# Diagonal score strips that skip columns above the diagonal, with every second tile's strips reversed

## The edit

Strip j of a diagonal unit leaves out its first 32 x j columns, where every query precedes every key of the strip. In odd key tiles the strips are turned over: strip j holds keys of the block 3 - j, so that it leaves out 32 x (3 - j) columns, and V of each such tile is laid out in the same order of keys. What is left out holds older values in PSUM, so `probs` of an odd tile is multiplied as int32 by a table of 0 and 1, loaded once by a new transfer; even tiles keep the select. TensorE's strips are issued in the order of the columns that each column group has streamed so far. V and F of the first half are made in strips instead of whole.

```diff
-WHOLE_TILE = [("E", 0, 0), ("O", 0, 0), ("E", 0, 1), ("O", 0, 1), ("V", 0), ("F", 0)]
+WHOLE_TILE = [("E", 0, 0), ("O", 0, 0), ("E", 0, 1), ("O", 0, 1)]
...
-                          ("KFIRST", 0, (1,)), ("KFIRST", 0, (0,)), ("BIAS", 0), ("QEDGE", 1), ("QLOAD", 1), ("KEDGE", 1),
+                          ("KFIRST", 0, (1,)), ("KFIRST", 0, (0,)), ("BIAS", 0), ("KEEP", 0), ("QEDGE", 1), ("QLOAD", 1), ("KEDGE", 1),
...
+        def turned_over(kt):
+
+
+            return kt % 2 == 1
+
+        def keys_of_strip(kt, j):
+
+            first = kt % HT * P + STRIP * (P // STRIP - 1 - j if turned_over(kt) else j)
+            return slice(first, first + STRIP)
...
+            streamed = [0] * (P // STRIP)
+
+            def in_turn(columns_of_strip):
+
+
+                turn = sorted(range(len(columns_of_strip)), key=lambda j: (streamed[j], streamed[j] + columns_of_strip[j]))
+                for j in turn:
+                    streamed[j] += columns_of_strip[j]
+                return turn
+
             def strips(to, stationary, moving, start, stop):
 
-                for j in range(0, P, 32):
-                    mm = nc.tensor.matmul(to[j:j + 32, :], stationary[:, j:j + 32], moving, start=start, stop=stop)
+                passes = 4 if stationary.dtype == F32 else 1
+                for j in in_turn([passes * math.prod(moving.shape[1:])] * (P // STRIP)):
+                    rows = slice(j * STRIP, (j + 1) * STRIP)
+                    mm = nc.tensor.matmul(to[rows, :], stationary[:, rows], moving, start=start, stop=stop)
                 return mm
 
             def whole(to, stationary, moving, start, stop):
 
+                streamed[:] = [max(streamed)] * len(streamed)
...
-                        mm = times(pp[:, bank, c * P:(c + 1) * P], xn_T[:, i, c * P:(c + 1) * P], w_v[:, i, :],
-                                   i == 0, i == NC - 1)
+                        for j in in_turn([4 * P] * (P // STRIP)):
+                            mm = nc.tensor.matmul(pp[j * STRIP:(j + 1) * STRIP, bank, c * P:(c + 1) * P],
+                                                  xn_T[:, i, keys_of_strip(c, j)], w_v[:, i, :],
+                                                  start=i == 0, stop=i == NC - 1)
...
-                        for j in range(0, P, STRIP):
+                        turn = in_turn([width] * (P // STRIP))
+                        for j in [STRIP * j for j in turn]:
...
-                strips(st[:, unit % ST_BANKS, 0:n],
-                       k_stack[0:ROWS, kt // HT, s % KV, kt % HT * P:(kt % HT + 1) * P],
-                       q_stack[0:ROWS, s % QBUF, h * HALF + first:h * HALF + first + n], True, True).then_inc(st_full, 1)
+                skipped = [0] * (P // STRIP)
+                if z in DIAGONAL:
+
+                    skipped = [STRIP * (P // STRIP - 1 - j if turned_over(kt) else j) for j in range(P // STRIP)]
+                for j in in_turn([n - skip for skip in skipped]):
+                    rows, skip = slice(j * STRIP, (j + 1) * STRIP), skipped[j]
+                    mm = nc.tensor.matmul(st[rows, unit % ST_BANKS, skip:n],
+                                          k_stack[0:ROWS, kt // HT, s % KV, keys_of_strip(kt, j)],
+                                          q_stack[0:ROWS, s % QBUF, h * HALF + first + skip:h * HALF + first + n],
+                                          start=True, stop=True)
+                mm.then_inc(st_full, 1)
...
-                    for h in range(R):
+                    for h in in_turn([4 * n] * R):
...
+            pool.wait_ge(keep_loaded, 16)
             for z in range(NZ):
                 if z in DIAGONAL:
 
                     pool.wait_ge(exp_done, R * (z + 1))
-                    nc.gpsimd.affine_select(out=probs[:, z % PBUF, :, 0:P], in_=probs[:, z % PBUF, :, 0:P],
-                                            pattern=[[0, R], [1, P]], compare_op=ALU.is_ge, fill=0.0,
-                                            base=0, channel_multiplier=-1).then_inc(masked, 1)
+                    if turned_over(QUADS[z][1]):
+
+                        bits = probs[:, z % PBUF, :, 0:P].bitcast(I32)
+                        nc.gpsimd.tensor_tensor(bits, bits, keep[:, None, :].to_broadcast([P, R, P]),
+                                                ALU.mult).then_inc(masked, 1)
+                    else:
+                        nc.gpsimd.affine_select(out=probs[:, z % PBUF, :, 0:P], in_=probs[:, z % PBUF, :, 0:P],
+                                                pattern=[[0, R], [1, P]], compare_op=ALU.is_ge, fill=0.0,
+                                                base=0, channel_multiplier=-1).then_inc(masked, 1)
...
+def kept_of_turned_tile():
+
+
+    import numpy as np
+    place = np.arange(P)
+    key = (P // STRIP - 1 - place // STRIP) * STRIP + place % STRIP
+    return np.ascontiguousarray((place[None, :] >= key[:, None]).astype(np.int32))
```

More of the change, by code:

```diff
@@ L17 @@
 import functools
+import math
 import concourse.bass as bass
@@ L23 @@
 BF16 = mybir.dt.bfloat16
+I32 = mybir.dt.int32
 ALU = mybir.AluOpType
@@ L334, with build @@
 SPLIT_BASE = {s: sum(SPLITS[j] for j in range(s)) for s in range(STEPS)}
-def build(nc, x, wqk, wv, wo, wf, wscale, wbias, rope_q, rope_k, edge_q, edge_k, out):
+def build(nc, x, wqk, wv, wo, wf, wscale, wbias, rope_q, rope_k, edge_q, edge_k, kept, out):
     with ExitStack() as ctx:
@@ L368, in build @@
         ident16 = sb("ident16", [P, P], BF16)
+        keep = sb("keep", [P, P], I32)
         minus_half = sb("minus_half", [P, 1])
@@ L399, in build @@
         table_loaded = [sem("table_q_loaded"), sem("table_k_loaded")]
-        consts = sem("consts")
+        consts, keep_loaded = sem("consts"), sem("keep_loaded")
         k_edge_loaded = [sem(f"k_edge_loaded{i}") for i in range(2)]
@@ L653, in transfer @@
                 eng.dma_start(w_o[:, n, :], wo[n]).then_inc(wo_loaded, 16)
+            elif kind == "KEEP":
+                eng.dma_start(keep[:, :], kept[:, :]).then_inc(keep_loaded, 16)
             elif kind == "BIAS":
@@ L887, in weigh @@
                             continue
-                        for h in range(R):
+                        for h in in_turn([4 * (b - a)] * R):
                             mm = nc.tensor.matmul(sums_of(g)[32 * h:32 * h + 32, a:b], v_ones[:, kt, s % KV, :],
@@ L1316 @@
     shared["edge_q"], shared["edge_k"] = edge_tables()
+    shared["kept"] = kept_of_turned_tile()
     for name, a in shared.items():
```

## The computation

```python
xn = layernorm(x)                                  # x: 8 x 1024 x 512, float32
q = rope((xn @ wq) as 32 heads of 16); k = rope((xn @ wk) as 8 heads of 16)
v = (xn @ wv) as 8 heads                           # 4 query heads share one key head
scores = where(causal, q @ k.T / 4, -inf)          # 1024 x 1024 for each head
s = (softmax(scores) @ v) @ wo
g = silu(xn @ (weight * scale[:, None]).T + bias)
out = x + s * g
```

## Where the time went without the edit

| | |
|---|---|
| time, median of 3 runs | 328.13 us (327.33 to 329.19) |
| profiled execution, span of the slowest core | 324.0 us (cores 319.8 to 324.0) |
| TensorE busy | 309.5 us (96%) |
| VectorE busy | 250.9 us (77%) |
| ScalarE busy | 197.1 us (61%) |
| GpSimd busy | 126.9 us (39%) |
| chain that ended last, TensorE's share | 75%, of which score strips (`st`) 19% of the span |
| granted TensorE clock | 1.000 on core 0 |

### One profiled run, no edit

One profiled execution on the slowest core, in us unless ns is written; L12 is line 12 of the kernel. 1 busy time (PEld: TensorE's weight loads), 2 busy tenths in 40 slices (PEclk: granted clock), 3 DMA queues, 4 the chain that ended last, 5 costly groups with the idle time before them and its releaser, 6 DMA issues.

```text
span 324.0 us, 13595 instructions; the slowest of 8 cores (319.8 to 324.0 us)
## 1 busy us (share of the span) xinstructions
PE 309.5 (96%) x5943; PEld 179.5 (55%) x5943; DVE 250.9 (77%) x457; ACT 197.1 (61%) x436; POOL 126.9 (39%) x200
## 2 busy tenths in 40 slices
PE   6899988999999999999999999999999999999994
PEld 6866435586657855544545565565554555534440
DVE  4678789568898778989998868869999999921135
ACT  2114044645667557557784864866969787798950
POOL 5302878257466876442122123213122121224243
PEclk9999999999999999999999999999999999999999
DMA  7985793752033421721102002003020200000003
GB/s 181 314 275 132 159 189 60 210 119 50 24 76 96 92 51 36 193 74 46 43 4 54 35 3 88 35 2 86 4 54 3 57 3 4 4 4 0 4 2 130
DMA packets 15776, 24.26 MB, mean 75 GB/s; under 512 B 3566, under 2 KB 9574, under 8 KB 15590
## 3 DMA queue, kind: packets, MB, share of 16 engines
q1 hardware_dynamic: 14758, 22.22, 26.5%
q10 hardware_dynamic: 960, 1.18, 1.2%
HBM read 17.16 MB, written 6.03 MB: 72 GB/s over the span
## 4 chain that ended last, share of the span: by engine, by line
PE 75%; DVE 8%; DMA 6%; ACT 5%; issue 3%; SPq 2%; POOL 0%; DVEq 0%; ACTq 0%
PE pp L719 24%; PE st L719 19%; PE o_ps L894 16%; PE pp L826 7%; DVE mp L926 4%; ACT probs L1159 4%; PE pp L724 2%; PE pp L765 2%; DMA bias_bc<-bias 2%; DMA w_qk<-wqk 2%; PE pp L831 2%; DMA k_parts<-parts 1%; PE pp L849 1%; PE pp L889 1%; DMA q_stack<-m_rows 1%
## 5 line engine op out<-in xcount | busy, mean ns | idle before, releaser
L1159 ACT ACTIVATE probs<-st 128x512 f32<-128x512 f32 (+3 forms) x384 | 168.3, 495 | 76.5 <-PE st L719 74.8
L926 DVE TENSOR_REDUCE mp<-pp 128x1 f32<-128x512 f32 (+3 forms) x297 | 180.2, 651 | 29.1 <-PE pp L831 18.7
L719 PE MATMUL st<-q_stack,k_stack 99*32 99x512 bf16 (+3 forms) x1536 | 134.2, 327 | 1.9 <-ACT probs L1159 1.1
L1244 POOL TENSOR_SCALAR_AFFINE_SELECT probs<-probs 128x512 f32<-128x512 f32 x64 | 40.8, 638 | 108.8 <-ACT probs L1159 108.8
L719 PEld LDWEIGHTS st<-q_stack,k_stack 99*32 99x32 bf16 x1536 | 55.6, 96 | 42.6 <-ACT probs L1159 24.9
L894 PE MATMUL o_ps<-probs,v_ones 128*32 128x512 f32 (+3 forms) x704 | 75.6, 483 | 0.7 <-issue 0.7
L826 PE MATMUL pp<-k_stack,q_stack 96*32 96x352 bf16 (+11 forms) x916 | 67.3, 275 | 0.8 <-DVE mp L926 0.5
L719 PE MATMUL pp<-k_stack,q_stack 96*32 96x512 bf16 x512 | 52.4, 381 | 0.5
L831 PE MATMUL pp<-k_stack,q_stack 128*32 128x128 bf16 (+2 forms) x976 | 52.1, 200 | 0.3 <-issue 0.3
L826 PEld LDWEIGHTS pp<-k_stack,q_stack 96*32 96x32 bf16 x916 | 33.2, 96 | 25.0 <-issue 9.7
L831 PEld LDWEIGHTS pp<-k_stack,q_stack 128*32 128x32 bf16 x976 | 32.7, 97 | 17.4 <-issue 13.5
(11 more groups left out here) (91 smaller groups left out, 272.3 us busy)
## 6 DMA issues: line engine op xcount, KB each, us to landing
q_stack<-q_parts SPq DMA_DIRECT2D x15, 192.0 KB, 3.4
q_parts<-parts SPq DMA_DIRECT2D x9, 256.0 KB, 3.2
x_t<-x SPq DMA_DIRECT2D x8, 256.0 KB, 6.1
out<-x_t SPq DMA_DIRECT2D x8, 256.0 KB, 2.1
q_stack<-q_parts SPq DMA_DIRECT2D x15, 128.0 KB, 3.3
w_qk<-wqk SPq DMA_DIRECT2D x5, 256.0 KB, 8.8
cos_sin<-rope_q SPq DMA_DIRECT2D x2, 512.0 KB, 7.5
w_f<-wf SPq DMA_DIRECT2D x1, 1024.0 KB, 11.8
```

Of the source, the lines that this page charges most:

```text
L719: mm = nc.tensor.matmul(to[j:j + 32, :], stationary[:, j:j + 32], moving, start=start, stop=stop)
L926: nc.vector.tensor_reduce(mp[:, n % 2, h:h + heads, column], got[:, 0:heads * width].rearrange("p (h k) -> p h k", h=heads), AX.X, ALU.max ...
L1159: nc.scalar.activation(probs[:, z % PBUF, h, 0:n], st[:, unit % ST_BANKS, 0:n], ACT.Exp).then_inc(exp_done, 1)
L1244: nc.gpsimd.affine_select(out=probs[:, z % PBUF, :, 0:P], in_=probs[:, z % PBUF, :, 0:P], pattern=[[0, R], [1, P]], compare_op=ALU.is_ge, ...
```

## A guess before measuring

The prediction took TensorE to set the time in the long middle, with VectorE close behind in its second stretch. Sum: 328.1 - 3.3 (strips) + 0.6 (end) + 0.1 (mask load) = 325.5 us, range 322.8 to 329.0.

## On the chip

The kernel now needs 0.56% more time.

The change makes the kernel slightly slower. The median of 20 runs is 329.53 us against 327.78 us of the kernel before (20 runs); the ratio is 1.0056, 95% interval 1.0034 to 1.0078, that is +1.8 us (1.1 to 2.6). Two runs of the kernel before and one of the changed one, 345.9 to 373.0 us long, belong to a slower state of the chip and are left out of the ratio. The forecast was 325.5 us. Of the profiled execution, the slowest core's span is 327.4 us (cores 322.3 to 327.4).

The account below looks back on a forecast made before the run.

Parts of the forecast that it names:

- TensorE sets the time, and what it streams less is time: Long middle: TensorE, busy 39.58 and 39.54 of 40 us, waits for nobody, so fewer streamed columns mean less time.
- The gain of the strips: Diagonal units: 256 units skip 48 columns in the mean, 5.3 us if all used; 60 to 65% counted, 3.3 us.
- The multiply's length: 32 masks on GpSimd: integer multiply instead of the 0.64 us select, taken as +0.65 us each.
- the rival in which it takes three times as long: Integer multiply three times the select's 0.64 us or more, reaching narrow tiles' weighing: 334 us; slower by over 0.5%: 0.12.
- In the middle that is hidden: Middle tiles: the longer masks cost nothing, since TensorE weighs a tile two tiles later.
- The end: Last tile, an odd one: the mask's end releases TensorE, so the longer multiply adds 0.6 us.
- V and F in strips: nothing: First half: V and F made in strips stream as many columns as before, so no change in time.
- the share of the new 64 KB load: Load of the mask: delays later loads by one issue, about 0.5 us, with slack; at most 0.1 us added.

Follow-up runs that it names:

- all eight kernels: The kernel before, the changed kernel and the six follow-up kernels, each made from one of these by a further edit; their times differ.

## Review

### Why the prediction was wrong

**The measured outcome and its main cause.** 329.5 us against 327.8, ratio 1.0056 (1.0034 to 1.0078), was forecast as 325.5. The main cause is that the integer multiply on GpSimd costs 1.7 us, more than the 1.2 us that the skipped columns bring; some 0.6 us more are lost in a stall of TensorE. The multiplies alone, in the kernel before, give 1.0052 (1.0025 to 1.0080). Three of the 32 make up that loss, two by holding VectorE up and the last by ending later: with selects at tiles 9, 29 and 95 (of 96, numbered from 0) and the 29 other multiplies in place, the ratio is 0.9992 (0.9963 to 1.0022).

**"TensorE sets the time, and what it streams less is time": this step failed.** It was read from 39.5 busy microseconds of 40. Matmul records overlap and cover the gaps between bursts: counted by columns at 2.4 GHz, TensorE streams for 93% of tiles 48 to 56 and 92% of tiles 64 to 72, and its weight loads waited 10.9 of the 25 us from 280 us on for ScalarE's exponentials. With streaming alone cut by 4.9 us in tiles 32 to 95 (a shorter weighing of V), these tiles took 3.1 us less. So TensorE is a part of the pace there and not all of it. That ScalarE and VectorE are the rest is read from the waits; no run shortened either of them.

**The gain of the strips: 3.3 us forecast, 1.2 measured.** The count of what is removed was right (5.1 to 5.3 us of streaming); the share of it that turns into time was put at 60 to 65% and is about a quarter. Streaming all columns again, with all else as changed, takes 330.7 us, 1.0094 of the kernel before, against 1.0056. In tiles 32 to 95 the uneven skip saves 0.64 of 2.6 us, and an even skip of 48 columns on each strip 1.3 us. So half of the 2.6 us stays hidden in both shapes, and a further quarter is lost with the uneven one. That this quarter goes because the longest of four strips stays as long as it was fits the trace: after a wait for an exponential, strips of 256, 224, 192 and 160 columns started together, and the next four started together 0.11 us later, the time of 256 columns. The forecast did name strips held behind one another, but gave it too little weight, and it gave none to waits after which the four strips start level again.

**The multiply's length: right.** 1.28 us against the select's 0.65; the estimate was +0.65 us, and +0.63 it was. No int32 penalty was seen, so the rival in which it takes three times as long did not happen.

**"In the middle that is hidden": this step failed.** TensorE's wait for the mask is indeed hidden, two tiles long. But the multiply holds up VectorE: two of VectorE's operations with two SBUF inputs start during a multiply and take 1.30 us for 0.68 and 1.38 for 0.72, on all cores. VectorE is close to full there (11.4 us busy of the 12.5 of tiles 8 to 12, and 10.9 of the 11.3 of tiles 28 to 32, core 0 before), so tiles 8 to 12 take 12.97 us for 12.47 and tiles 28 to 32 11.94 for 11.29. The side of the cost that was missed is 1.2 us, about what the strips bring.

**The end: right.** +0.6 us was forecast and the stretch from the last tile's first exponential on takes 12.53 us for 11.90 (medians of the cores). TensorE waits 0.91 us for the last mask, where it had waited 0.18; and a division step on VectorE (two SBUF inputs) that runs into that multiply takes 0.77 us for 0.29. The end of the changed kernel, slowest core:

```profile
316.30 1.27 POOL L1289 TENSOR_TENSOR probs<-probs,keep 128x512 int32<-128x512 int32 x1
...
316.95 0.77 DVE L486 TENSOR_TENSOR a_pair<-xn,r_sum 128x128 f32<-128x128 f32 x1
317.62 0.16 PEld L930 LDWEIGHTS pp<-probs,v_ones 128*32 128x32 f32 x8 [1.82 <-POOL probs L1289]
317.62 0.43 PE L930 MATMUL pp<-probs,v_ones 128*32 128x128 f32 x8 [0.91 <-POOL probs L1289]
```

The same division step in the kernel before, core 0:

```profile
314.27 0.29 DVE L482 TENSOR_TENSOR a_pair<-xn,r_sum 128x128 f32<-128x128 f32 x1
```

**"V and F in strips: nothing": doubtful.** They stream the same columns, but add 120 matmuls and as many weight loads. All 8 cores then stall for 0.9 to 2.2 us near 112 us, in the middle of one weighing and beside a fetch of instructions; two cores did before, for 0.5 and 0.9 us, and one tile later weight loads waited 0.7 us on three. With V and F whole again the stall is back to two cores and the time to 1.0023 (0.9991 to 1.0055), an interval that overlaps that of the changed kernel. The times of the transfers say that it is the fetch: on all 8 cores TensorE goes on 1.3 to 1.7 us after the block of instructions has come, and the stall is longest, 2.2 us, on the two cores where the block comes last. That the strips of V and F make it come late rests on traces of one execution each. The Trainium skill, "Runtime: NRT & Kernel Launch", section Instruction fetch mechanics, has instructions fetched in 16 KiB blocks by a DMA queue of the sequencer's own, at a cost "mostly hidden"; the blocks of 16 KB agree, and a stall of 2.2 us beside one shows a place where it was not hidden.

**What stays open.** The differences of all stretches from tile 8 on sum to +1.4 us of the +1.8. The rest lies ahead of tile 8 or in the noise: there the cores of one kernel lie 2.6 to 5.2 us apart, and the share of the new 64 KB load, for which at most 0.1 us was forecast, was not separated. Waits of the same kind stand there too: between 61 and 75 us weight loads wait 1.0 to 1.7 us with no semaphore named on 2 cores of the kernel before and 5 of the changed one, and go on 1.3 to 1.8 us after a block of instructions has come.

### What to carry to other kernels

Do not read "bound by TensorE" from matmul busy time: look at what the weight loads wait for, and count columns. When work moves onto GpSimd, look up which VectorE operations with two SBUF inputs run beside it, since the cost sits in those few places and can be avoided one by one. Do not count on an uneven saving on strips that run side by side: here it brought half of what an even saving of as many columns did (0.64 against 1.3 us in tiles 32 to 95).

### What the runs showed of the hardware that was not expected

- An integer multiply of 128 x 512 on GpSimd takes 1.28 us, as long as a float32 one (1.28 us for `gate<-gate,y_f` on GpSimd).
- Two VectorE operations with two SBUF inputs that started during such a multiply ended 0.55 us after it and took 0.62 and 0.66 us more than without it, while VectorE's reductions from PSUM beside it kept their length (0.55 us at 88.25 us, during the multiply from 88.13 to 89.47).
- In all eight kernels, the 36 places in tiles 17 and 18 where TensorE's weight loads wait over 0.65 us with no semaphore named end 1.15 to 1.71 us after the last packet of a 16 KB block of instructions.
- After the stalls of 2.24 and 2.23 us, and not after those of 0.9 to 1.7 us, TensorE's granted clock fell to its lower level (1.2 GHz) for 3.4 us. On core 1 it shows as 0.61 in the stretch from 115 to 118.5 us. Tiles 16 to 20 then took 16.0 us on these two cores, and 13.1 to 13.9 on the others.
